# Where the edge-feature product of a graph layer is formed, and a gather that accumulates

**Trace summary.** One profiled execution on the slowest core, in us unless ns is written; L12 is line 12 of the kernel. 1 busy time (PEld: TensorE's weight loads), 2 busy tenths in 40 slices (PEclk: granted clock), 3 DMA queues, 4 the chain that ended last, 5 costly groups with the idle time before them and its releaser, 6 DMA issues. The chain is left out here.

```text
span 8670.7 us, 194488 instructions
## 1 busy us (share of the span) xinstructions
PE 4983.3 (57%) x44832; PEld 4148.8 (48%) x44833; DVE 5234.4 (60%) x18608; ACT 3812.9 (44%) x11245; POOL 6235.7 (72%) x6844
## 2 busy tenths in 40 slices
PE   0222222222388888888874544445554488878887
PEld 0111111111277777777763444444444466657776
DVE  6666666666677777777766222222222377778888
ACT  3000000000277777777762222222222355558887
POOL 0777777777377777777762777777777766669998
PEclk9999999999999999999996555555555588889999
DMA  4222222222153333333350222222222233338887
GB/s 154 56 57 56 57 56 57 56 57 56 43 172 81 81 81 81 81 81 81 81 76 20 79 80 79 79 80 79 80 79 79 81 72 71 73 70 209 207 207 196
DMA packets 904036, 762.90 MB, mean 88 GB/s; under 512 B 352948, under 2 KB 810867, under 8 KB 903988
## 3 DMA queue, kind: packets, MB, share of 16 engines
q1 hardware_dynamic: 692698, 392.17, 18.2%
q0 software_dynamic: 188224, 341.43, 13.5%
q10 hardware_dynamic: 23066, 28.74, 1.0%
HBM read 479.93 MB, written 281.95 MB: 88 GB/s over the span
## 5 line engine op out<-in xcount | busy, mean ns | idle before, releaser
L1357 POOL DMA_INDIRECT rows_by_target<-send_msg,send_want x1708 | 1640.2, 960 | 666.3 <-issue 519.1
L1022 POOL DMA_INDIRECT layer_bt<-table_b,layer_row x1708 | 1619.1, 948 | 649.8 <-issue 514.0
L592 POOL DMA_INDIRECT rows_by_source<-sort_edge,sort_row_i x1612 | 1563.6, 970 | 686.9 <-issue 479.1
L1421 PE MATMUL send_ps_x<-lut_x,send_hot_t 128*128 x5124 | 896.5, 364 | 1065.0 <-ACT send_msg L1382 1051.6
L1421 PEld LDWEIGHTS send_ps_x<-lut_x,send_hot_t 128*128 128x128 bf16 x5124 | 685.9, 139 | 1230.1 <-issue 1176.7
L1401 DVE COPY send_msg<-send_ps_x 128x384 f32<-128x384 f32 x427 | 238.0, 557 | 1598.9 <-DMA rows_by_target<-send_msg,send_want 1598.9
L553 PE MATMUL sort_pre<-sort_hot,earlier_b 128*128 128x392 bf16 x403 | 204.2, 507 | 1536.2 <-DVE sort_hot L491 1536.2
L1203 PE MATMUL layer_ps_ag<-lut,layer_hot_t 128*128 x5124 | 871.1, 277 | 312.4 <-DVE layer_prod L1113 305.6
L573 ACT ACTIVATE sort_edge<-sort_lo 128x12 f32 (+1 forms) x403 | 87.5, 217 | 1919.0 <-DMA sort_edge<-edge_attr 1873.5
L1786 POOL TENSOR_SCALAR target_hot<-iota,target_dest,target_weight 128x128 f32<-128x128 f32 x902 | 784.1, 877 | 104.1 <-DVE target_weight L1874 97.2
L553 PEld LDWEIGHTS sort_pre<-sort_hot,earlier_b 128*128 128x128 bf16 x403 | 41.9, 104 | 1621.3 <-DVE sort_hot L491 830.8
(11 more groups left out here) (237 smaller groups left out, 13401.0 us busy)
## 6 DMA issues: line engine op xcount, KB each, us to landing
target_msg<-rows_by_target SPq DMA_DIRECT2D x451, 256.0 KB, 3.8
weights_row<-rows_by_target SPq DMA_DIRECT2D x451, 136.0 KB, 2.6
layer_row<-rows_by_source SPq DMA_DIRECT2D x427, 140.0 KB
target_line<-sources_by_target SPq DMA_DIRECT2D x451, 128.0 KB, 3.4
sort_edge<-edge_attr SPq DMA_DIRECT2D x402, 140.0 KB, 2.4
layer_bt<-table_b,layer_row POOLq DMA_INDIRECT x1708
rows_by_target<-send_msg,send_want POOLq DMA_INDIRECT x1708, 2.4
rows_by_source<-sort_edge,sort_row_i POOLq DMA_INDIRECT x1612, 2.3
```

What stands on the lines that cost most here:

```text
L592: nc.gpsimd.indirect_dma_start(c.rows_s[:, :], bass.IndirectOffsetOnAxis(row_i[:, q, 0, j:j + 1], 0), edge[:, q, j, :], None).then_inc(edg ...
L1022: nc.gpsimd.indirect_dma_start(bt[:, q, j, :], None, c.tab_b[0:pl.n, :], bass.IndirectOffsetOnAxis(row_i[:, q, j, DST:DST + 1], 0)).then_i ...
L1357: nc.gpsimd.indirect_dma_start(c.rows_d[:, :], bass.IndirectOffsetOnAxis(want[:, q, j:j + 1], 0), msg[:, q, j, :], None).then_inc(sent[q], 16)
L1421: last = t_.matmul(ps_x[t][:, j, 0:W], hot_t[:, t, j * P:(j + 1) * P], c.lut_x[:, bass.ds(blocks[j // UNIT[0]] * (3 * W) + k * W, W)], sta ...
```

**Starting point.**

- Time, median of 3 runs (lowest to highest): 8,666.07 us (8,664.09 to 8,671.41)
- Profiled execution: its time, its span: 8,672.47 us, 8,670.7 us
- GpSimd (POOL) busy: 6,235.7 us, 72%
- VectorE (DVE) busy: 5,234.4 us, 60%
- TensorE (PE) busy, weight loads (PEld): 4,983.3 us, 57%; 4,148.8 us, 48%
- ScalarE (ACT) busy: 3,812.9 us, 44%
- Granted TensorE clock, mean: 0.848
- DMA: 762.90 MB, mean 88 GB/s

**Computes.**

```python
ni = x[src]
nj = x[tgt]
mask = (edge_attr[:, 0:1] < 8).astype(x.dtype)
fcat = jnp.concatenate([ni, nj, ni - nj, edge_attr[:, :EDGE_F]], axis=1)   # EDGE_F = 65
f = jax.nn.elu(fcat @ Wf + bf) * mask
q = ni @ Wq
k = f @ Wk
a = jnp.tanh(q * k * scale @ Wa)
...
z = s * f
aggr = jax.ops.segment_sum(z, src, num_segments=N_NODES)
return (x + aggr) @ Wu + bu
```

**Modification.** The sort pass now loads the 70 attributes into a tile of their own (`raw`), turns the first 65 on TensorE, multiplies them with `w4`, and scatters the product (128 floats) with the first attribute and the five fields as one row of 134 floats. Layer 0 reads that row; its gather of `table_b` rows goes into the row's first 128 floats with `compute_op=ALU.add`, and VectorE adds the row to PSUM. The turning of attributes, its eviction, the fp32 matmul with `w4` and the tile `bt` leave layer 0. GpSimd's wait for `pre_ready` ahead of the gather goes too: the load of the row has that wait already.

```diff
-SRC_1, SRC_HI, DST_LO, DST, DROW = 65, 66, 67, 68, 69
+FIRST_ATTR, SRC_1, SRC_HI, DST_LO, DST, DROW = 128, 129, 130, 131, 132, 133
+SW = 134
...
-    c.rows_s = nc.dram_tensor("rows_by_source", [pl.dump[0] + G * P, attr], f32).ap()
+    c.rows_s = nc.dram_tensor("rows_by_source", [pl.dump[0] + G * P, SW], f32).ap()
...
     # sort pass, SP: the load
-                    wait(sp, edge_done[q], at.uses(SLOTS, 0, -1) * (16 * G))
+                    wait(sp, attr_turned, at.g(1 - SLOTS))
+                    wait(sp, first_ready, at.g(1 - SLOTS))
...
-                        sp.dma_start(edge[:, q, :, :].rearrange("p g n -> p (g n)"),
-                                     attr_v[:, bass.ds(at.g() * (G * attr), G * attr)]).then_inc(edge_in[q], 16)
+                        sp.dma_start(raw[:, q, :, :].rearrange("p g n -> p (g n)"),
+                                     attr_v[:, bass.ds(at.g() * (G * attr), G * attr)]).then_inc(raw_in[q], 16)
...
     # sort pass, TensorE
+                def turn_attr(at, ahead):
+                    q = at.slot(SLOTS, ahead)
...
+                    wait(pe, attr_t_ready, at.g(ahead))
+                    for j in range(G):
+                        last = t.transpose(ps_attr[0:c.ef, j * P:(j + 1) * P], raw[:, q, j, 0:c.ef], c.ident[:, :])
+                    last.then_inc(attr_turned, 1)
+
+                def product(at):
+                    pe.wait_ge(attr_t_ready, at.g(1))
+
+                    wait(pe, y_out, at.g(1 - 2))
+                    for j in range(G):
+                        last = t.matmul(ps_y[at.slot(2)][:, j, :], attr_t[:, at.slot(2), j * P:(j + 1) * P], c.w4[:, :],
+                                        start=True, stop=True)
+                    last.then_inc(y_ready, 1)
...
+                def body(at):
+                    if at.has(0):
+                        prefix(at)
+                    if at.has(1):
+                        turn_attr(at, 1)
+                    if at.has(0):
+                        product(at)
...
     # sort pass, ScalarE
+                def evacuate_attr(at, ahead):
+                    act.wait_ge(attr_turned, at.g(ahead + 1))
+
+                    wait(act, y_ready, at.g(ahead + 1 - 2))
+                    nc.scalar.activation(attr_t[:, at.slot(2, ahead), :], ps_attr[0:c.ef, :], ACT.Copy).then_inc(attr_t_ready, 1)
+
+                def fields(at):
                     q = at.slot(SLOTS)
 
-                    act.wait_ge(edge_in[q], at.uses(SLOTS) * 16 + (16 if at.last else 0))
+                    wait(act, edge_done[q], at.uses(SLOTS, 0, -1) * (16 * G))
+                    nc.scalar.activation(edge[:, q, :, FIRST_ATTR], raw[:, q, :, 0], ACT.Copy).then_inc(first_ready, 1)
...
+                    act.wait_ge(y_ready, at.g(1))
+                    nc.scalar.activation(edge[:, q, :, 0:P], ps_y[at.slot(2)], ACT.Copy).then_inc(y_out, 1)
...
     # layer 0, GpSimd
                     pool.wait_ge(row_in[q], at.uses(4) * 16)
-                    wait(pool, pre_ready, at.g(1 - 4))
                     pool.sem_inc(gather_step, 1)
                     for j in range(G):
                         nc.gpsimd.indirect_dma_start(
-                            bt[:, q, j, :], None, c.tab_b[0:pl.n, :],
-                            bass.IndirectOffsetOnAxis(row_i[:, q, j, DST:DST + 1], 0)).then_inc(b_in[q], 16)
+                            row[:, q, j, 0:d], None, c.tab_b[0:pl.n, :],
+                            bass.IndirectOffsetOnAxis(row_i[:, q, j, DST:DST + 1], 0),
+                            compute_op=ALU.add).then_inc(b_in[q], 16)
...
     # layer 0, ScalarE: evacuate_attr is gone; VectorE
-                    v.tensor_tensor(ps_ag[t][:, :, 0:d], ps_ag[t][:, :, 0:d], bt[:, q, :, :], ALU.add).then_inc(pre_ready, 1)
+                    v.tensor_tensor(ps_ag[t][:, :, 0:d], ps_ag[t][:, :, 0:d], row[:, q, :, 0:d], ALU.add).then_inc(pre_ready, 1)
...
     # layer 0, TensorE: turn_attr is gone
                     for j in range(G):
                         for k in range(3):
-                            t_.matmul(ps_ag[t][:, j, :], hot_t[:, t, j * P:(j + 1) * P],
-                                      c.lut[:, bass.ds(blocks[j // UNIT[0]] * (3 * AGW) + k * AGW, AGW)],
-                                      start=(k == 0), stop=False)
-                        last = t_.matmul(ps_ag[t][:, j, 0:d], attr_t[:, t, j * P:(j + 1) * P], c.w4[:, :],
-                                         start=False, stop=True)
+                            last = t_.matmul(ps_ag[t][:, j, :], hot_t[:, t, j * P:(j + 1) * P],
+                                             c.lut[:, bass.ds(blocks[j // UNIT[0]] * (3 * AGW) + k * AGW, AGW)],
+                                             start=(k == 0), stop=(k == 2))
                     last.then_inc(ag_ready, 1)
```

More of the change, by code:

```diff
@@ L21 @@
 EPS = 1e-5
-SRC_1, SRC_HI, DST_LO, DST, DROW = 65, 66, 67, 68, 69
-META = 5
+FIRST_ATTR, SRC_1, SRC_HI, DST_LO, DST, DROW = 128, 129, 130, 131, 132, 133
+SW = 134
 T_META = 4
@@ L62, in gnn @@
     nb, hid, ef = pl.nb, pl.hid, pl.ef
-    assert d == P and ef == SRC_1 and attr == ef + META
+    assert d == P == FIRST_ATTR
     c = Shared()
@@ L141, in gnn @@
         c.fill_d = sb("fill_d", [P, G, TW])
-        with nc.sbuf_tensor("fill_s", [P, G, attr], f32) as c.fill_s:
+        with nc.sbuf_tensor("fill_s", [P, G, SW], f32) as c.fill_s:
             setup_phase(nc, c)
@@ L316, in sort_phase @@
         row_i = s.sb("row_i", [P, SLOTS, 2, G], i32)
-        edge = s.sb("edge", [P, SLOTS, G, attr])
+        raw = s.sb("raw", [P, SLOTS, G, attr])
+        attr_t = s.sb("attr_t", [c.ef, 2, G * P])
+        edge = s.sb("edge", [P, SLOTS, G, SW])
         edge_i = edge[:, :, :, :].bitcast(i32)
@@ L320, in sort_phase @@
         add = [s.bank(f"add{u}")[:, 0:2 * nb].rearrange("p (k n) -> p k n", k=2) for u in range(U)]
+        ps_attr = s.bank("ps_attr")
+        ps_y = [s.bank(f"ps_y{u}")[:, :].rearrange("p (g n) -> p g n", g=G) for u in range(2)]
         edge_done = [s.sem(f"edge_done{q}") for q in range(SLOTS)]
-        edge_in = [s.sem(f"edge_in{q}") for q in range(SLOTS)]
+        raw_in = [s.sem(f"raw_in{q}") for q in range(SLOTS)]
         (s_ends, s_tails, s_pad, s_key, s_cnt, s_sign, s_tot, s_base, s_bot, s_blkw, s_blkr) = s.sems(
@@ L349, in _ @@
                 v.memset(ends[:, :, :], nb * P).then_inc(s_pad, 1)
-                v.memset(edge[:, :, :, :], 0.0).then_inc(s_pad, 1)
+                v.memset(raw[:, :, :, :], 0.0).then_inc(s_pad, 1)
                 v.memset(c.accd[:, c.LAST, :], 0.0).then_inc(s_pad, 1)
@@ L449, in sort_phase @@
         (row_cast, rank_a, rank_b, run_ready, hot_ready, prefix_ready, row_bits_b, row_bits_c, row_bits_e, row_ready,
-         fields_ready, filled_s, x_in, pool_step) = s.sems(
+         fields_ready, filled_s, x_in, pool_step, attr_turned, attr_t_ready, first_ready, y_ready, y_out) = s.sems(
             "row_cast rank_a rank_b run_ready hot_ready prefix_ready row_bits_b row_bits_c row_bits_e row_ready "
-            "fields_ready filled_s x_in pool_step")
+            "fields_ready filled_s x_in pool_step attr_turned attr_t_ready first_ready y_ready y_out")
         groups = C // G
@@ L466, in body @@
                     q = at.slot(SLOTS)
-                    wait(sp, edge_done[q], at.uses(SLOTS, 0, -1) * (16 * G))
+                    wait(sp, attr_turned, at.g(1 - SLOTS))
+                    wait(sp, first_ready, at.g(1 - SLOTS))
                     if at.last:
-                        sp.dma_start(edge[:, q, 0:pl.peeled, :].rearrange("p g n -> p (g n)"),
-                                     attr_v[:, LAST * G * attr:]).then_inc(edge_in[q], 16)
-                        sp.dma_start(edge[0:pl.rest, q, pl.peeled, :], c.edge_attr[whole:, :]).then_inc(edge_in[q], 16)
-                    else:
-                        sp.dma_start(edge[:, q, :, :].rearrange("p g n -> p (g n)"),
-                                     attr_v[:, bass.ds(at.g() * (G * attr), G * attr)]).then_inc(edge_in[q], 16)
+                        sp.dma_start(raw[:, q, 0:pl.peeled, :].rearrange("p g n -> p (g n)"),
+                                     attr_v[:, LAST * G * attr:]).then_inc(raw_in[q], 16)
+                        sp.dma_start(raw[0:pl.rest, q, pl.peeled, :], c.edge_attr[whole:, :]).then_inc(raw_in[q], 16)
+                    else:
+                        sp.dma_start(raw[:, q, :, :].rearrange("p g n -> p (g n)"),
+                                     attr_v[:, bass.ds(at.g() * (G * attr), G * attr)]).then_inc(raw_in[q], 16)
                 run_groups(sp, groups, 0, body, peel=1)
@@ L546, in _, with prefix @@
                 t = nc.tensor
-                def body(at):
+                def turn_attr(at, ahead):
+                    q = at.slot(SLOTS, ahead)
+                    last_one = at.groups is not None and at.u + ahead == LAST
+                    pe.wait_ge(raw_in[q], at.uses(SLOTS, ahead) * 16 + (16 if last_one else 0))
```

(36 more changed lines are left out.)

**After the run.** New time over old: 1.1231, so slower.

The kernel after takes 9,734.51 us (median of 4 runs, 9,732.91 to 9,735.22), the kernel before 8,667.07 us beside it: 1,067 us more, a ratio of 1.1231 (95% interval 1.1211 to 1.125). The profiled execution has a span of 9,733.1 us.

The account below looks back on a forecast made before the run. The prediction took GpSimd (POOL) to set the pace where the change acts: 8,666 us plus 8 for a later first scatter plus 120 for accumulating gathers made 8,794, given as 8,790 us, range 8,658 to 9,100.

Parts of the forecast that it names:

- 70 ns for the add: Layer 0: each accumulating gather costs POOL 70 ns more than 948; over 1,708 gathers 120 us, all on the path.
- The forecast's own rule, 171 us for every 100 ns: Layer 0: every further 100 ns on each accumulating gather would add 171 us to the kernel.
- Who bounds layer 0: Layer 0: POOL's gathers set the pace, not TensorE; 5.01 us per group of four, 427 groups about 2,140 us.
- Taking the product's matmuls out of layer 0 gives nothing: Layer 0: removing the product (308 us in 1,000) and its transposes is off the path and should give nothing.
- The product fits into the sort pass: Sort pass: 2.2 us more TensorE and 1.5 us more ScalarE in each 5.1 us group fit behind POOL.
- A later first scatter, 8 us allowed: Sort pass: wider padding rows delay the first scatter; 8 us allowed.
- The other side: Layer 0: accumulating gather costs POOL what a plain one does; 8,674 us, no difference; chance of within 0.2%: 0.38.

**Why the prediction was wrong.**

It forecast 8,790 us with an upper bound of 9,100, and the kernel took 9,734.5. The direction and the place held, and so did the mechanism, that GpSimd's time for a gather is paid in full; one term of the sum, the price of an accumulating gather, was far too small.

- **The failed step: 70 ns for the add.** The forecast let each gather of layer 0 cost 70 ns more when it accumulates, 120 us in all, and said that no row priced it. It costs 600 ns more: 1,548 instead of 948 ns on GpSimd, 1,025 us of busy time in 1,708 gathers. That is the main cause of the outcome. The accumulate put alone into the kernel before took it to 9,678 us with the same 1,548 ns; the whole change with the gather made plain, which then overwrites the product, took 8,727 us, with gathers of 949 ns. The forecast's own rule, 171 us for every 100 ns, gives 1,025 us with the measured price. The range went wrong with it: its upper bound allowed for some 250 ns.
- **Who bounds layer 0: held.** The forecast said that GpSimd's gathers, not the busy TensorE, set the pace. They did so before (948 ns of work and 304 ns between, 5.01 us a group) and after (1,548 and 305 ns, 7.41 us a group), and in 1,000 us GpSimd waited for data 0.9 us before and 14.3 us after.
- **Taking the product's matmuls out of layer 0 gives nothing: held.** With the gather plain, TensorE had 666 instead of 852 us of work in 1,000 us, and layer 0 still took 2,157 us from first to last gather, as against 2,152.
- **The product fits into the sort pass: nearly held.** TensorE and ScalarE took the work on without becoming the limit, with 2.4 and 1.1 us more a group where 2.2 and 1.5 were forecast, although TensorE's granted clock was 0.56 there; GpSimd waited less than 1 us in 1,000 for ScalarE. What was missed is that the scatters, which now carry 536 instead of 280 bytes a row, took 996 instead of 970 ns in the mean. Times 1,612 that is the 42 us by which the pass, from first to last scatter, grew. The median scatter is 959 ns in both; but between 1,000 and 1,140 us about one in eight takes longer than 1.1 us, up to 1.34 us, as against one in sixteen, up to 1.18 us, before. Why was not tested. The bytes of a row alone do not explain it: the send pass's scatters carry 784 bytes a row, and take 960 ns in the mean and 1.11 us at most.
- **A later first scatter, 8 us allowed: held,** 9.7 us. What made it later was not separated.
- **The other side, an accumulating gather at the price of a plain one with 8,674 us in all: fell.** The price was 600 ns above, and even with a plain gather the kernel took 8,727 us.

**What to carry to other kernels.**

Where one queue's instructions follow each other without a wait, price each of them before the work beside it: the forecast for a new form of instruction is its duration times its count, and a form that no trace shows deserves a range as wide as the instruction is long. An add folded into an indirect DMA is not free of engine time here: it cost GpSimd 0.6 us a tile, while VectorE's own add of 512 columns took 0.7 us for four tiles, was still needed, and had idle time around it. Work taken off a busy engine pays when that engine ends the wait; here the queue beside it did, and the matmuls taken out of layer 0 gave nothing.

**What the runs showed of the hardware.**

**The cost of an accumulating gather lies on GpSimd and does not follow its bytes.** With half the bytes in each row an accumulating gather took 1,537 ns, with whole rows 1,535 ns in the same kernel. In layer 0 from 3,000 to 4,000 us the DMA view (queue: packets, MB, share of 16 engines) has for the software queue, which carries GpSimd's gathers, in the kernel before

```profile
q0 software_dynamic: 25538, 52.35, 20.8%
```

and in the kernel after

```profile
q0 software_dynamic: 77760, 35.42, 29.5%
```

For 800 and 540 gathers that is 32 packets and 65 KB each before, 144 packets and 66 KB each after: 112 packets more for the 128 rows of a tile, with the bytes unchanged. The DMA engines' time for one gather doubled, from 4.2 to 8.7 us summed over the engines (0.208 x 16 x 1,000 / 800 and 0.295 x 16 x 1,000 / 540), yet all traffic together kept them only 43% busy, and POOL's duration hardly varies (1,547 to 1,666 ns), so no sign of back-pressure is seen.

The packets of the whole span, counted by size (each count includes the smaller sizes), are in the whole change with its gather made plain, in the whole change, and in the whole change with four unlike gathers in each group, namely accumulating ones of 128 rows, of 128 half rows and of 64 rows, and a plain one of 64 rows:

```profile
DMA packets 904035, 878.03 MB, mean 101 GB/s; under 512 B 352948, under 2 KB 753139, under 8 KB 903988
DMA packets 1095331, 878.03 MB, mean 90 GB/s; under 512 B 352948, under 2 KB 971763, under 8 KB 1095284
DMA packets 1020179, 836.05 MB, mean 89 GB/s; under 512 B 407604, under 2 KB 889779, under 8 KB 1020132
```

With the add, the second line has 128 packets more of 512 bytes to 2 KB for each of 1,708 gathers, and 16 fewer of 2 KB or more: a plain gather moves eight rows in one packet of 4,096 bytes, an accumulating one each row in a packet of its own. Both have 16 small packets besides. The third line has 176 packets fewer than the second for each of 427 groups. Its sizes fit one packet for each accumulated row again: 192 a group lie between 512 bytes and 2 KB where the second line has 512, and these are 128 rows and 64 rows. So the accumulating gather of 64 rows made 80 packets, and the plain one 32.

That speaks against the nearest explanation, that GpSimd's extra time is the writing of one more descriptor for each packet more. The packets that an accumulating gather has over a plain one fell from 112 to 48 with half the rows. GpSimd's extra time fell only from 586 ns (1,535 less 949) to 492 ns (1,431 less 939), where an equal price for each packet would give 251 ns. So the number of packets can explain a smaller part of it at most; what GpSimd does in the rest is not shown.

The Trainium skill, page "Collectives: The Full Stack", section "Part 3: Why 7× under link rate — side-by-side accounting", says of a collective's ReduceScatter that its add needs two source reads, so two read descriptors are emitted for each chunk where a copy has one. The doubled DMA time of a gather, 4.2 to 8.7 us, would agree with it; but the packets became smaller at the same time, and no run here separates the two.

The page "DMA: Bandwidth & Descriptors" of the Trainium skill, section "SWDGE vs HWDGE vs iDMA", says that GpSimd builds a pair of descriptors for each operation and that a packet holds preferably up to 4,096 bytes. The plain gather's packets of 4,096 bytes agree; those of an accumulating gather, with one row of 512 bytes each, stay far below that size.

**TensorE's clock fell in the sort pass, where its work grew, and in layer 0, where it shrank.** Before, the sort pass ran at a granted clock of 1.00 (2.4 GHz) with TensorE busy for 26% of the time. After, busy time by stretch (us, then busy us of PE, PEld, DVE, ACT and POOL, then the clock, DMA share and GB/s) shows:

```profile
220.00:240.00 20.00, 13.48 (x117) 11.79 (x115) 18.00 (x70) 8.49 (x31) 15.43 (x16) 1.00 0.32 91
240.00:260.00 20.00, 11.12 (x74) 9.88 (x75) 12.28 (x48) 5.36 (x21) 15.43 (x16) 0.84 0.26 81
260.00:280.00 20.00, 14.92 (x78) 13.06 (x77) 12.39 (x48) 5.93 (x24) 15.21 (x16) 0.50 0.26 80
```

With the transposes and the fp32 product added, TensorE is busy for 56% to 75% of these stretches, and the clock goes from 1.00 to 0.50 (1.2 GHz) between 240 and 260 us; from 340 to 2,000 us its mean is 0.56. The fp32 matmul with `w4` has a mean of 402 ns in the sort pass where it had 276 in layer 0. In 1,000 us of layer 0 the clock was 1.00 before, with TensorE busy for 852 us; 0.75 with the accumulating gathers, busy for 608 us; 0.86 with the accumulate put alone into the kernel before, busy for 720 us; and 1.00 with plain gathers and the matmuls gone, busy for 666 us. Why the levels differ was not tested. GpSimd set the pace of both stages, so the lower clock cost nothing that can be seen here.
